# Score maxima of five head pairs with both heads in the two row halves of the array

**Profile.** The page is one execution under the profiler, slowest core; times in us unless marked ns, Lnnn a source line. Parts: engine busy times, 40 slices in busy tenths (PEclk is TensorE's granted clock), DMA queues, the critical chain, the costliest instruction groups (busy, mean ns, idle before and its releaser), DMA issues.

```text
span 236.9 us, 8446 instructions; the slowest of 8 cores (235.0 to 236.9 us)
## 1 busy us (share of the span) xinstructions
PE 227.5 (96%) x3050; PEld 168.1 (71%) x3050; DVE 174.9 (74%) x315; ACT 147.1 (62%) x223; POOL 170.6 (72%) x136
## 2 busy tenths in 40 slices
PE   6988799999999999999999999999999999999995
PEld 6823366556665665666676666788999899899994
DVE  1879579679888788878888899774658658766433
ACT  2376675585576656766756756576635576677671
POOL 5479899999676877587784968896343665876572
PEclk9999999999999999999999999999999999999999
DMA  4976647935208424430800430000000000000000
GB/s 119 238 218 155 158 103 189 268 91 120 86 3 185 109 90 95 108 91 4 191 11 4 116 88 3 0 3 3 3 3 3 6 1 3 3 1 26 3 0 25
DMA packets 11031, 17.31 MB, mean 73 GB/s; under 512 B 2024, under 2 KB 6128, under 8 KB 10992
## 3 DMA queue, kind: packets, MB, share of 16 engines
q1 hardware_dynamic: 10864, 16.76, 28.0%
q10 hardware_dynamic: 128, 0.02, 0.1%
HBM read 7.06 MB, written 0.26 MB: 31 GB/s over the span
## 4 chain that ended last, share of the span: by engine, by line
PE 84%; issue 4%; DMA 3%; ACT 3%; DVE 3%; ACTq 1%; SPq 1%; POOL 0%; DVEq 0%; POOLq 0%
PE psum L534 10%; PE psum L538 10%; PE psum L500 10%; PE psum L577 6%; PE psum L579 6%; PE psum L575 6%; PE psum L476 3%; PE psum L742 3%; PE psum L744 3%; PE psum L743 3%; PE psum L718 3%; PE psum L722 3%; PE psum L719 3%; DMA q_both<-mrow 2%; DVE mcol L1100 2%
## 5 line engine op out<-in xcount | busy, mean ns | idle before, releaser
L1016 POOL TENSOR_TENSOR probs_lo<-probs 128x1024 f16<-128x1024 f32 x48 | 96.7, 2023 | 33.2 <-ACT probs L870 32.2
L1100 DVE TENSOR_REDUCE mcol<-psum 128x1 f32<-128x1024 f32 x64 | 77.3, 1220 | 13.7 <-PE psum L500 12.2
L870 ACT ACTIVATE probs<-psum 128x1024 f32<-128x1024 f32 x64 | 65.5, 1025 | 31.2 <-PE psum L534 27.6
L575 PE MATMUL psum<-v_ext,probs 128*128 128x65 f16 x512 | 53.7, 192 | 0.0
L577 PE MATMUL psum<-v_ext,probs 128*128 128x64 f16 x512 | 53.7, 195 | 0.0
L579 PE MATMUL psum<-v_ext,probs_lo 128*128 128x65 f16 x512 | 53.5, 191 | 0.0
L575 PEld LDWEIGHTS psum<-v_ext,probs 128*128 128x128 bf16 x512 | 47.7, 97 | 5.7
L577 PEld LDWEIGHTS psum<-v_ext,probs 128*128 128x128 bf16 x512 | 47.6, 97 | 5.5
L579 PEld LDWEIGHTS psum<-v_ext,probs_lo 128*128 128x128 f16 x512 | 47.6, 99 | 0.0
L1034 POOL TENSOR_TENSOR h_lo<-h 128x256 f16<-128x256 f32 x48 | 30.6, 648 | 11.9 <-ACT h L908 10.7
L534 PE MATMUL psum<-q_both,k_one 65*128 65x512 f16 (+1 forms) x160 | 38.3, 336 | 0.6 <-DMA q_both<-mrow 0.6
(11 more groups left out here) (119 smaller groups left out, 423.1 us busy)
## 6 DMA issues: line engine op xcount, KB each, us to landing
stage<-late SPq DMA_DIRECT2D x9, 512.0 KB, 5.9
k_stack<-k_nat SPq DMA_DIRECT2D x32, 128.0 KB, 2.4
q_both<-q_nat SPq DMA_DIRECT2D x16, 128.0 KB, 2.5
k_one<-k_nat SPq DMA_DIRECT2D x16, 128.0 KB, 2.4
stage<-w_rest SPq DMA_DIRECT2D x3, 384.0 KB, 7.8
q_both<-q_nat SPq DMA_DIRECT2D x16, 64.0 KB, 2.3
xb<-x SPq DMA_DIRECT2D x2, 256.0 KB, 4.4
stage<-w_first SPq DMA_DIRECT2D x3, 128.0 KB, 4.8
```

What stands on the lines that cost most here:

```text
L575: pe.matmul(o, ph, v[:, 0:HEAD + 1], start=(kt == 0 and t == 0), stop=False, skip_group_check=True)
L870: nc.scalar.activation(probs[:, g % RING, :], unit_banks(("scores", g)).rearrange("p a b -> p (a b)"), ACT.Exp, scale=SCALE).then_inc(s_ex ...
L1016: nc.gpsimd.tensor_tensor(probs_lo[:, g % RING, :], p, high_half(p), ALU.subtract).then_inc(s_lop, 1)
L1100: nc.vector.reduce_max(mcol[:, pair % 2, h, t:t + 1], unit_banks(("max", m)), AX.XY).then_inc(s_red, 1)
```

**Timings so far.**

| what | value |
|---|---|
| time, median of 3 (range) | 238.73 us (237.97 to 239.74) |
| the profiled execution: time, span of its slowest core | 238.49 us, 236.9 us |
| PE busy | 227.5 us (96%) |
| DVE, POOL, ACT busy | 174.9 us (74%), 170.6 us (72%), 147.1 us (62%) |
| share of PE in the chain that ended last | 84% |
| max tiles, TensorE: stacked (L500, 128 rows) | 33.5 us in 116 matmuls; 1.5 us idle before them, 1.2 of it for q_both<-q_nat |
| max tiles, VectorE: reductions (L1100) | 77.3 us in 64, 1.220 us each |
| granted TensorE clock | full in all 40 slices |

**Computes.**

```python
x = x + attn(layernorm(x))        # x: (4, 1024, 128) float32
x = x + ffn(layernorm(x))

def attn(x):                      # 16 heads of 64
    q, k, v = (einsum('bsd,dhk->bshk', x, W) + b for W, b in ...)
    scores = einsum('bqhk,bshk->bhqs', q, k) / sqrt(64)
    ctx = einsum('bhqs,bshk->bqhk', softmax(scores), v)
    return layernorm(x + einsum('bqhk,hkd->bqd', ctx, Wo) + bo) * gamma + beta

def ffn(x):                       # 8 experts, top 2, hidden 512, relu
    routed = softmax(x @ Wr + br), the two largest kept and renormalised
    return sum over e of routed[e] * (relu(x @ W1[e] + b1[e]) @ W2[e] + b2[e])
```

**Modification.** For pairs 3 to 7 (`JOINT = 3`) a max tile is 128 queries of both heads against one half of the keys. Its two matmuls contract over 64 rows each, head 0 in partitions 0 to 63 and head 1 in 64 to 127, read from q_nat and k_nat in their natural order, and write the two banks of the unit. VectorE reduces each tile to two columns of mhalf, and after a pair's eighth tile takes the larger of the two key halves into mcol. Both heads' rows go through bank 7 in one transpose and one DMA, at the place where head 0's went. The tiles of pairs 1 and 2, which were read from the stacked copies, are read from the natural order too (64 rows), one head to a tile. The tiles run up to 12 ahead of the steps where it was 9; the loads of the late weights wait for the rows of a pair; of steps 8 to 43 VectorE makes the low half of the probabilities in every sixth where it was every fourth, and GpSimd in the others, add_rows moves from step 10 to step 55, the low part of the third weight from step 3 to step 6, and the routing's steps move by one.

```diff
@@ -42,6 +42,7 @@
 
 
 STEPS = 8
+JOINT = 3
 TOTAL = PAIRS * STEPS
 LAG = 3
 RING = 4
@@ -90,10 +91,10 @@
         return [("proj", 2, "k0"), ("proj", 0, "v1"), ("rows", 0, 1), ("proj", 2, "k1"), ("proj", 2, "q"),
                 ("proj", 1, "v0"), ("rows", 1, 0), ("proj", 1, "v1")][s]
     if p < SPLIT:
-        return [("proj", p + 2, "k0"), ("rows", p, 1), ("proj", p + 2, "k1"), ("proj", p + 2, "q"),
+        return [("proj", p + 2, "k0"), ("rows", p, 1) if p < JOINT else None, ("proj", p + 2, "k1"), ("proj", p + 2, "q"),
                 ("ctx", p - 1, 0), ("rows", p + 1, 0), ("proj", p + 1, "v0"), ("proj", p + 1, "v1")][s]
-    return {0: ("rows", SPLIT, 1), 2: ("rows", SPLIT + 1, 0), 3: ("proj", SPLIT + 1, "v0"),
-            4: ("proj", SPLIT + 1, "v1"), 5: ("rows", SPLIT + 1, 1), 6: ("ctx", SPLIT - 1, 0),
+    return {2: ("rows", SPLIT + 1, 0), 3: ("proj", SPLIT + 1, "v0"),
+            4: ("proj", SPLIT + 1, "v1"), 6: ("ctx", SPLIT - 1, 0),
             8: ("ctx", SPLIT, 0), 11: CTX_BEHIND, 16: ("ctx", SPLIT, 1)}.get(g - SPLIT * STEPS)
 
 
@@ -115,7 +116,8 @@
 
 
 FIRST_MAX, NATURAL_MAX = 8, 6
-MAX_DONE = [8, 8, 9, 10, 12, 14, 15, 16]
+MAX_DONE = [8, 8, 9, 10, 12, 14, 15, 16, 17, 18, 20, 21, 22, 23, 25, 26, 27, 28]
+MAX_LEAD, MAX_LAST = 12, {45: 58, 46: 60, 47: 61, 48: 63}
 MAX_FASTER = 44
 
 
@@ -124,7 +126,7 @@
     def done(i):
         if i < 0:
             return FIRST_MAX
-        return MAX_DONE[i] if i < STEPS else min(i + 9 + max(0, min(i - MAX_FASTER, 4)), 8 * PAIRS)
+        return MAX_DONE[i] if i < len(MAX_DONE) else MAX_LAST.get(i, min(i + MAX_LEAD, 8 * PAIRS) if i < 45 else 8 * PAIRS)
     return range(done(g - 1), done(g))
 
 
@@ -158,7 +160,7 @@
 
 def low_by_vector(g):
 
-    return (STEPS <= g < MAX_FASTER and g % 4 == 3) or g in (53, 55, 56, 58, 60, 61, 63)
+    return (STEPS <= g < MAX_FASTER and g % 6 == 4) or g in (53, 55, 56, 58, 60, 61, 63)
 
 
 def lows_done(g, by_vector):
@@ -166,6 +168,7 @@
     return sum(1 for i in range(g + 1) if low_by_vector(i) == by_vector)
 
 
+LOADS_BEHIND_ROWS = {STEPS - 2: (1, 2), 2 * STEPS - 3: (3, 4), 3 * STEPS - 3: (5, 6), 4 * STEPS - 3: (7, 8)}
 LATE_STEP = {min(4 + 6 * i, 50): i for i in range(LATE)}
 WARM = 20
 WARM_BETWEEN = 3, 2
@@ -173,7 +176,7 @@
 HBUF = 8
 SLOTS = 2 * UNITS
 
-LOGITS, LOGITS_SHIFTED, LOGITS_EXP, ROUTING = (1, 28), (2, 29), (4, 31), (6, 33)
+LOGITS, LOGITS_SHIFTED, LOGITS_EXP, ROUTING = (2, 29), (3, 30), (4, 32), (6, 34)
 ROUTING_REST, ROUTING_T, B2_TERM = (8, 35), (13, UNITS + 13), (15, UNITS + 15)
 CONTEXT_LEFT, PAIR_BEFORE_LAST = {2: TOTAL - 2, 3: TOTAL - 1}, 4
 LAST_CTX, LAST_OUT, NORM_B, RESIDUAL_B, NORMALISE_B, X2_B = 5, 8, 11, 17, 22, 25
@@ -225,11 +228,12 @@
 
         q_nat, k_nat = sb("q_nat", [P, 2, 2, QUERIES], F16), sb("k_nat", [P, 2, 2, KEYS], F16)
         q_both = sb("q_both", [P, STACKS, 2, 2, QUERIES], F16)
-        q_stack, q_max = q_both[:, :, :, 0, :], q_both[:, :, :, 1, :]
+        q_stack, q_max = q_both[:, :, 0, :, :], q_both[:, :, 1, :, :]
         k_stack = sb("k_stack", [P, STACKS, 2, KEYS], F16)
         k_one = sb("k_one", [P, STACKS, 2, KEYS], F16)
         v_ext = sb("v_ext", [P, 2, KT, 2, V1 + 1], F16)
         mcol, mrow = sb("mcol", [P, 2, 2, QT], F32), sb("mrow", [QT, 2, 2, P], F16)
+        mhalf, mrow_joint = sb("mhalf", [P, 2, 2, 2, QT], F32), sb("mrow_joint", [2 * QT, 2, P], F16)
         probs, probs_lo = sb("probs", [P, RING, 2 * 512], F32), sb("probs_lo", [P, RING, 2 * 512], F16)
         rden = sb("rden", [P, 2, QT], F32)
         ctx = sb("ctx", [P, 2, QT, P], F32)
@@ -274,6 +278,7 @@
         s_kq = [sem(f"stacks_placed{b}") for b in range(STACKS)]
         s_lo1 = [sem(f"second_stacks_placed{b}") for b in range(STACKS)]
         s_mx, s_red = sem("max_scores_ready"), sem("tile_max_done")
+        s_mc = sem("joint_max_ready")
         s_mt, s_mr = sem("max_transposed"), sem("max_rows_ready")
         s_row = [sem(f"max_row_placed{h}") for h in range(2)]
         s_S, s_exp = sem("scores_ready"), sem("exp_done")
@@ -396,7 +401,7 @@
                 sp.wait_ge(s_phi, PROJ_AT[pair, "q"] + 1)
                 for h in range(2):
                     high = q_nat[h * HEAD:(h + 1) * HEAD, pair % 2, 0, :].unsqueeze(1).to_broadcast([HEAD, 2, QUERIES])
-                    sp.dma_start(q_both[0:HEAD, b, h, :, :], high).then_inc(s_kq[b], 16)
+                    sp.dma_start(q_both[0:HEAD, b, :, h, :], high).then_inc(s_kq[b], 16)
 
             def place_q_low(pair):
                 b = pair % STACKS
@@ -425,17 +430,14 @@
                     if use[2] == "q" and use[1] >= 2:
                         place_q_high(use[1])
                         place_q_low(use[1])
-                if g == 3:
-                    sp.wait_ge(s_wl, 4)
-                    load_late(1)
-                    load_late(2)
-                if g == STEPS - 1:
-                    sp.wait_ge(s_wl, 5)
-                    load_late(3)
-                if g - 2 in LATE_STEP and LATE_STEP[g - 2] + SLOTS_STAGE < LATE:
-                    i = LATE_STEP[g - 2]
-                    sp.wait_ge(s_lwl, i + 1)
-                    load_late(i + SLOTS_STAGE)
+                if g in LOADS_BEHIND_ROWS:
+                    sp.wait_ge(s_row[0], 16 * (use[1] + 1))
+                    for i in LOADS_BEHIND_ROWS[g]:
+                        if i < SLOTS_STAGE:
+                            sp.wait_ge(s_wl, i + 2)
+                        else:
+                            sp.wait_ge(s_lwl, i - SLOTS_STAGE + 1)
+                        load_late(i)
             for a in range(2):
                 sp.wait_ge(s_cb, EXPERTS * (a + 1))
                 sp.dma_start(out[:, HT * a:HT * (a + 1), :], xb[:, HT * a:HT * (a + 1), :]).then_inc(s_out[a], 16)
@@ -487,10 +489,20 @@
             def max_tile(m):
                 pair, h, t = m // 8, m // 4 % 2, m % 4
                 b = pair % STACKS
-                if m < NATURAL_MAX:
-                    pe.wait_ge(s_phi, PROJ_AT[0, "k1"] + 1)
+                if pair >= JOINT:
+                    t, c = m % 8 // 2, m % 2
+                    pe.wait_ge(s_phi, PROJ_AT[pair, "q"] + 1)
+                    pe.wait_ge(*unit_free(("max", m)))
+                    for i in range(2):
+                        r = slice(i * HEAD, (i + 1) * HEAD)
+                        ins = pe.matmul(unit_banks(("max", m))[:, i, :], q_nat[r, pair % 2, 0, t * P:(t + 1) * P],
+                                        k_nat[r, pair % 2, 0, c * 512:(c + 1) * 512], start=True, stop=True)
+                    ins.then_inc(s_mx, 1)
+                    return
+                if not NATURAL_MAX <= m < FIRST_MAX:
+                    pe.wait_ge(s_phi, PROJ_AT[pair, "k1" if pair == 0 else "q"] + 1)
                     r = slice(h * HEAD, (h + 1) * HEAD)
-                    q, k = q_nat[r, 0, 0, :], k_nat[r, 0, 0, :]
+                    q, k = q_nat[r, pair % 2, 0, :], k_nat[r, pair % 2, 0, :]
                 else:
                     pe.wait_ge(*stacks_placed(pair))
                     q, k = q_stack[:, b, h, :], k_stack[:, b, h, :]
@@ -502,6 +514,12 @@
                 ins.then_inc(s_mx, 1)
 
             def rows_of_max(pair, h):
+                if pair >= JOINT:
+                    pe.wait_ge(s_mc, pair - JOINT + 1)
+                    pe.wait_ge(*bank7_free(("rows", pair, h)))
+                    pe.transpose(psum[0:2 * QT, 7, 0:P], mcol[:, pair % 2, :, :].rearrange("p h t -> p (h t)"),
+                                 ident[:]).then_inc(s_mt, 1)
+                    return
                 pe.wait_ge(s_red, 8 * pair + 4 * h + 4)
                 pe.wait_ge(*bank7_free(("rows", pair, h)))
                 pe.transpose(psum[0:QT, 7, 0:P], mcol[:, pair % 2, h, :], ident[:]).then_inc(s_mt, 1)
@@ -519,12 +537,13 @@
                 if g == 0:
                     pe.wait_ge(s_ones, STACKS)
                 if g == FIRST_USE[pair]:
+                    pe.wait_ge(*stacks_placed(pair))
                     pe.wait_ge(*second_stacks_placed(pair))
                 if UNIT_BEFORE["scores", g]:
                     pe.wait_ge(*unit_free(("scores", g)))
                 q = slice(q0, q0 + nq)
                 for second in range(2):
-                    if second and g == FIRST_USE[pair, h]:
+                    if second and g == FIRST_USE[pair, h] and (pair < JOINT or h == 0):
                         pe.wait_ge(s_row[h], 16 * (pair + 1))
                     for i, kt in enumerate(keys):
                         k = slice(kt * P, (kt + 1) * P)
@@ -815,6 +834,8 @@
                     act.wait_ge(*stacks_placed(pair - 2))
                 if (pair, piece) == (2, "k0"):
                     act.wait_ge(s_mx, NATURAL_MAX)
+                elif pair >= 3 and piece == "k0":
+                    act.wait_ge(s_mx, 8 * (pair - 1))
                 if piece == "q":
                     nc.scalar.activation(q_nat[:, pair % 2, 0, :], src, ACT.Identity, bias=bias).then_inc(s_phi, 1)
                 else:
@@ -827,6 +848,13 @@
```

(20 more changed lines are left out.)

**Estimate beforehand.** TensorE, busy for all of 20.00 us, was taken to bound the steps; 238.7 + 2.8 (64-row tiles) + 8.0 (stalls) - 1.2 (stacked queries) - 1.1 (transposes) = 247.2, so about 247 us, range 241 to 252.

**After the run.** Run time went up by 10.9%.

The changed kernel takes 265.49 us (median) where the one before takes 239.11: a ratio of 1.1095, 95% interval 1.1063 to 1.1128. One of the changed kernel's six executions, of 290.20 us, had the cores of one die at a clock of 0.80 to 0.81 and is not in the ratio; the median of the other five is 264.94 us. The profiled execution has a span of 262.5 us on its slowest core, core 0.

A forecast was written before the change was run, and what follows sets the result against it.

The forecast's parts named there:

- the length of a stall: TensorE ahead of the joint rows of pairs 3 to 7: about 1.6 us with the merge, five times, +8.0 us.
- a joint tile gains nothing: 40 joint tiles on TensorE: 0.22 us for overlapping matmuls plus 0.20 for mode changes, 0.42 against 0.43 stacked.
- 64-row tiles of one head cost: 16 tiles of pairs 1 and 2: 0.2 us more each, less where two stand together, +2.8 us.
- the wait for the stacked queries: TensorE's wait of 1.22 us for the stacked queries is taken away, -1.2 us.
- five transposes: Five transposes taken away from TensorE's queue, 1.1 us by an estimate of 0.22 each.

**Why the prediction was wrong.**

**The main cause.** The direction and the mechanism were right: the schedule puts a pair's last max tile directly ahead of the transpose that makes rows of its maxima, TensorE waits for VectorE five times, and nothing gives it back. The time came out 18 us above the 247 forecast, outside the range of 241 to 252, because these waits were longer than their term and two other costs were not in the sum. The waits are 14.1 us in the trace, where the sum had 8.0. The fall of the granted clock behind four of them is 7.7 us, as the run with matmuls put into the waits shows (ratio 1.1095 without them, 1.0771 with them, 257.78 us, clock 1.000). VectorE's hold-ups by GpSimd are most of the rest: steps 18, 19 and 42, in which TensorE waits for VectorE, took 3.9 us longer than before, and only 1.0 us longer in the run next named. With the tiles a step earlier and VectorE's low halves at their old steps the kernel took 241.07 us, a ratio of 1.0046, so the three together account for all but about 1 us of the loss.

**The step that failed first: the length of a stall, 1.6 us.** The prediction took the reduction of the last tile and about 0.1 us more for the merge, in which VectorE takes the larger of the two key halves' maxima (8 elements in each partition). The five waits measured 2.4 to 3.6 us, 2.8 on average, 14.1 us and not 8. In four of the five the reduction came when it should (0.5 us after the tile's start, 1.23 us long); in that of pair 5 it came 1.27 us after, since VectorE was still busy. The merge began 0.17 us behind the reduction and took 0.53 to 1.83 us, and each of the five ended 0.02 to 0.03 us after an instruction of GpSimd: at 82.68, for one, after 82.65. With GpSimd idle it took 0.17 us. From its end to the transpose pass another 0.25 to 0.41 us, which the prediction had left out as well; with GpSimd idle in four of the stalls their waits were still 1.9 to 2.7 us. The Trainium skill, "SBUF — State Buffer", section "Who interferes with whom", says that a VectorE instruction with two SBUF inputs contends with a GpSimd instruction that reads SBUF, and that the order of issue decides which of the two is blocked. This trace agrees: merge and low half have two such inputs and are held by a GpSimd instruction that began before them, while the reductions, which read PSUM, stay at 1.22 us beside GpSimd's work.

**The step that was missing: the clock.** The page before showed the granted clock full in all slices, and the prediction priced a stall at its own length, with no term for the clock. Behind the first stall the clock is 0.50 from 84 to 89 us and full again from 91, and the scores last 1.06 us for 0.59. Of five waits of 2.4 to 3.6 us, four were followed by such a stretch on this core; the one that wasn't, of 2.42 us, was the shortest. On five other cores that same wait was followed by one, while on three cores a wait of 2.58 us wasn't, so the runs give no length that is safe.

**The second missing step: VectorE's low halves of the probabilities.** The prediction passed over the new rule, which has VectorE make them in every sixth step and not in every fourth; it took VectorE to have slack (16.82 of 20 us). The sum of VectorE's work did not matter: in the changed kernel VectorE makes 13 low halves for 16 and spends 23.8 us on them for 20.6. The new steps are the ones in which GpSimd splits a late weight, and one low half that starts 0.05 us behind GpSimd takes 3.16 us for 1.21. The reductions and the reads of bank 7 queue up behind it, and TensorE with them: steps 18 and 19 took 4.16 and 3.36 us for 2.72 and 2.53. With the five stalls in place this was partly covered; with the tiles a step earlier, putting the low halves back at their old steps was worth about 12 us (252.95 us, ratio 1.0567, against 241.07 us, ratio 1.0046), two stretches at half clock included.

**What held: a joint tile gains nothing.** The forecast was 0.42 us for a joint tile against 0.43 for a stacked one. Around a joint tile the trace of the changed kernel shows:

```profile
91.86 0.60 PE L553 MATMUL psum<-q_both,k_one 65*128 65x512 f16 x2
93.12 0.39 PE L498 MATMUL psum<-k_nat,q_nat 64*128 64x512 f16 x2
93.45 0.39 PE L464 MATMUL psum<-xT_hi,w_hi 128*128 128x512 f16 x1
```

From the scores ahead to the tile, with the context between them, it is 1.26 us, where it was 1.18 around a stacked tile (79.89 to 81.07 in the kernel before), and from the tile to the next matmul 0.33. So 0.08 us of going in and 0.33 us are 0.41, against 0.46 at the same place before and 0.43 around most stacked tiles. The matmuls of the two halves overlap, and going into and out of 64-row matmuls eats what that saves. The Trainium skill, "TensorEngine Tiling (Array Packing)", section "Key Properties", says that different tiles work in parallel and that a change of the tiling mode drains the array first. The trace agrees with the first (0.39 us for the two matmuls), and the 0.1 us or so that each change costs fits the second. For the joint tiles the forecast passed over those that stand two together, as some do near the end of the schedule. In the kernel before and in the changed one, two tiles and the next matmul:

```profile
142.94 1.02 PE L500 MATMUL psum<-k_stack,q_both 128*128 128x512 f16 x4
143.80 0.22 PE L457 MATMUL psum<-w_hi,xT_hi 128*128 128x128 f16 x1
```

```profile
164.06 0.61 PE L498 MATMUL psum<-k_nat,q_nat 64*128 64x512 f16 x4
164.60 0.23 PE L459 MATMUL psum<-w_hi,xT_hi 128*128 128x128 f16 x1
```

They take 0.54 us for 0.86, and with 0.1 for going in they save some 0.2 us; there are too few such places to show in the time. With the tiles a step earlier, the low halves at their old steps and pairs 1 and 2 read from the stacked copies, the kernel took 239.67 us, 0.9996 of the time before, with all 40 joint tiles still in it.

**What held: 64-row tiles of one head cost.** Forecast was 2.8 us more for pairs 1 and 2, read in 64 rows, and 1.2 us less for the wait for the stacked queries, 1.6 in all. From step 3 to step 18 the changed kernel loses 3.1 us on the one before, after being 1.6 us ahead at step 3. With the stalls and the low halves put right, reading these tiles from the stacked copies again took the time from 241.07 to 239.67 us, a gain of 1.4; with VectorE's hold-ups left in, the same edit was worth nothing (252.95 and 252.88 us).

**A term without a row.** The sum took off 1.1 us for five transposes at an estimate of 0.22 each, which no row shows. In the kernel before, most of these transposes took 0.11 to 0.13 us from their start to the next matmul, so five are some 0.6 us.

**Left open.** How the loss of 26.2 us (0.1095 of 239.1) divides depends on the order in which the causes are taken away, since the stalls seem to cover part of VectorE's lateness. The old rule for the low halves was not tried with the stalls in place, and the later loads were not taken back by themselves.

**What to carry to other kernels.**

Where an engine runs in program order and is full, look for the distance between the last producer of a value and the instruction that waits for it: with one step more of distance the loss of 26.2 us was 13.6 here, and the price of a wait is its own length plus the slower clock that may follow it. Before work is moved between VectorE and GpSimd, lay VectorE's instructions with two SBUF inputs beside GpSimd's in time; a sum of busy time shows nothing of one holding the other up. And a lone pair of packed 64-row matmuls gave back in the changes of mode what the overlap saved, while two pairs together saved 0.2 us: look for places where several can stand together.

**What the runs showed of the hardware that was not expected.**

- A merge of 128x8 elements on VectorE took 0.17 us alone and up to 1.83 us beside a GpSimd instruction; each of the five held ones in the changed kernel ended within 0.03 us of GpSimd's end.
- Waits of 2.4 to 3.6 us on a TensorE that ran at full clock until then were followed on the slowest core in four of five cases by 3 to 7 us at half clock, in which TensorE was busy; the same wait was followed by one on some cores and not on others, and elsewhere waits of 1.6 to 1.8 us were too. Filling the five waits with eleven 512-column matmuls each kept the clock of both dies' median cores at 1.000.
